# Row blocks of a graph network's first layer: one 512-KB transfer for two blocks instead of two of 256 KB

### What is the reference?

```python
def _L0_gnn_ref(x, W, U, w_scale):          # W = adj
    Ws = 0.5 * (W + jnp.swapaxes(W, -1, -2))
    A = jax.nn.sigmoid(U @ U.T)
    K = Ws * A[None, :, :]
    deg = jnp.maximum(K.sum(axis=-1), EPS)
    d = jax.lax.rsqrt(deg)
    K = K * d[:, :, None] * d[:, None, :]
    return w_scale * jnp.einsum('bnm,bmc->bnc', K, x)
...
    x = _layernorm(x + _L0_gnn_ref(x, adj, L0_gnn_U, L0_gnn_w_scale), axis=-1)
    x = _layernorm(x + _L1_gnn_ref(x, adj, ...), axis=-1)   # three hops: h = relu(adj @ (h @ W + b))
    x = _layernorm(x + _L2_gnn_ref(x, adj, ...), axis=-1)   # adj^T @ (x @ W) + b
    x = _layernorm(x + _L3_gnn_ref(x, adj, ...), axis=-1)   # (adj @ x + x) @ W + b, normalised
```

### Which lines change?

Two neighbouring row blocks of a stripe (q = 0 and 1, q = 2 and 3) come as one transfer of 512 KB with runs of 4 KB. It is issued at odd q, after the column block of that q, and waits until both slots have been used. One semaphore for each pair tells that it has landed; the units of both q wait for it. Tiles, column blocks and the arithmetic stay as they were.

```diff
--- before.py
+++ after.py
@@ -128,7 +128,7 @@
         u_step = sem("u_step")
         u_rounded = sem("u_rounded")
         col_in = sems("col_in", Q)
-        row_in = sems("row_in", Q)
+        row_in = sems("row_in", Q // 2)
         x_in_done = sem("x_in_done")
         turned = sems("turned", Q)
         uu_done = sems("uu_done", Q)
@@ -280,12 +280,16 @@
                     sp.dma_start(col_ring[:, q, :, :],
                                  adj[bass.ds(b, 1), q * W:(q + 1) * W, bass.ds(i * P, P)]
                                  .rearrange("a (t p) c -> p (a t) c", p=P)).then_inc(col_in[q], 16)
-                    for free, count in row_free:
-                        sp.wait_ge(free[q], count)
-                    sp.dma_start(row_ring[:, q, :], row_block(b, i, q)).then_inc(row_in[q], 16)
-
-            def row_block(b, i, q):
-                return adj[bass.ds(b, 1), bass.ds(i * P, P), q * W:(q + 1) * W].rearrange("a p c -> p (a c)")
+                    if q % 2:
+                        g = q // 2
+                        for free, count in row_free:
+                            sp.wait_ge(free[q - 1], count)
+                            sp.wait_ge(free[q], count)
+                        sp.dma_start(row_ring[:, 2 * g:2 * g + 2, :].rearrange("p q w -> p (q w)"), row_block(b, i, g))\
+                          .then_inc(row_in[g], 16)
+
+            def row_block(b, i, g):
+                return adj[bass.ds(b, 1), bass.ds(i * P, P), g * 2 * W:(g + 1) * 2 * W].rearrange("a p c -> p (a c)")
 
             for dst, src in ((ident, ident_in), (w1s, w1), (w2s, w2), (wouts, wout), (mask, mask_in)):
                 sp.dma_start(dst[:, :], src).then_inc(consts_in, 16)
@@ -793,7 +797,7 @@
 
                 i = jj * 2 + s
                 n = b * T + i
-                dve.wait_ge(row_in[q], (n + 1) * 16)
+                dve.wait_ge(row_in[q // 2], (n + 1) * 16)
                 dve.wait_ge(at_hi[q], n + 1)
                 if first and q == 0:
                     dve.wait_ge(l2_used, b * T - 1 + s + OPEN_L2)
```

### What does the profiler show before the change?

The page is one execution under the profiler, slowest core; times in us unless marked ns, Lnnn a source line. Parts: engine busy times, 40 slices in busy tenths (PEclk is TensorE's granted clock), DMA queues, the critical chain, the costliest instruction groups (busy, mean ns, idle before and its releaser), DMA issues.

```text
span 2782.8 us, 42678 instructions
## 1 busy us (share of the span) xinstructions
PE 2291.0 (82%) x11383; PEld 1091.3 (39%) x11460; DVE 1302.2 (47%) x2669; ACT 970.5 (35%) x1996; POOL 603.6 (22%) x596
## 2 busy tenths in 40 slices
PE   4799887998789887897879977799878998789830
PEld 2345343443335343443434533344433534344310
DVE  6921368113962159412692227811395215941159
ACT  5811256102751047311481125610274104831001
POOL 2400133100430024100341013400053002410035
PEclk9999998999999999999999999999998999999965
DMA  8900867026850559206690076703594055910531
GB/s 221 297 30 16 288 197 248 1 102 220 268 160 16 207 156 298 73 16 239 184 296 15 32 275 207 234 0 128 195 276 150 16 204 153 311 66 16 204 128 60
DMA packets 372586, 431.34 MB, mean 155 GB/s; under 512 B 21107, under 2 KB 284277, under 8 KB 355957
## 3 DMA queue, kind: packets, MB, share of 16 engines
q1 hardware_dynamic: 369760, 420.33, 45.6%
q10 hardware_dynamic: 2708, 9.44, 1.2%
HBM read 417.11 MB, written 12.58 MB: 154 GB/s over the span
## 4 chain that ended last, share of the span: by engine, by line
PE 60%; DMA 14%; DVE 9%; issue 8%; ACT 6%; POOL 2%; SPq 1%; ACTq 1%; DVEq 0%; POOLq 0%
PE acc L448 16%; PE acc L415 8%; PE acc L414 8%; PE acc L413 8%; DMA col_ring<-adj 7%; DMA pair<-adj 7%; PE side L350 4%; PE acc L361 4%; PE acc L470 4%; ACT gate L612 3%; PE side L404 2%; PE side L386 1%; DVE at L803 1%; PE acc L368 1%; ACT pair L618 1%
## 5 line engine op out<-in xcount | busy, mean ns | idle before, releaser
L448 PE MATMUL acc<-at,xs 128*128 (+1 forms) x2048 | 495.3, 402 | 75.4 <-DVE xs L896 63.5
L1179 POOL TENSOR_TENSOR pair<-pair,gate 128x512 f32<-128x512 f32 x256 | 325.3, 1271 | 908.3 <-DVE pair L802 880.5
L350 PE MATMUL side<-ident,col_ring 128*128 128x128 f32 x2048 | 340.2, 290 | 209.3 <-DVE at L803 117.0
L350 PEld LDWEIGHTS side<-ident,col_ring 128*128 128x128 f32 x2048 | 228.6, 145 | 484.4 <-DMA col_ring<-adj 237.9
L802 DVE TENSOR_TENSOR pair<-row_ring,side 128x512 f32<-128x512 f32 x512 | 350.2, 684 | 112.0 <-issue 58.0
L413 PE MATMUL acc<-at,pair 128*128 128x512 f16 (+1 forms) x1024 | 388.1, 379 | 0.0
L414 PE MATMUL acc<-at,pair 128*128 128x512 f16 (+1 forms) x1024 | 388.1, 379 | 0.0
L415 PE MATMUL acc<-at,pair 128*128 128x512 f16 (+1 forms) x1024 | 388.1, 379 | 0.0
L609 ACT ACTIVATE at<-side 128x512 f32 (+1 forms) x512 | 305.6, 597 | 228.7 <-PE side L350 212.7
L803 DVE TENSOR_TENSOR at<-side,at 128x512 f32 (+1 forms) x512 | 349.9, 683 | 0.0
L448 PEld LDWEIGHTS acc<-at,xs 128*128 (+1 forms) x2048 | 208.5, 102 | 337.2 <-DVE xs L896 65.5
(11 more groups left out here) (143 smaller groups left out, 1920.8 us busy)
## 6 DMA issues: line engine op xcount, KB each, us to landing
col_ring<-adj SPq DMA_DIRECT2D x512, 256.0 KB, 4.6
row_ring<-adj SPq DMA_DIRECT2D x512, 256.0 KB, 4.5
pair<-adj SPq DMA_DIRECT2D x64, 1024.0 KB, 7.8
row_ring<-adj SPq DMA_DIRECT2D x32, 1024.0 KB, 6.7
col_ring<-adj SPq DMA_DIRECT2D x32, 1024.0 KB, 7.5
x<-x_in SPq DMA_DIRECT2D x8, 512.0 KB, 5.7
x_all<-x ACTq DMA_DIRECT2D x8, 512.0 KB, 3.1
y_all<-y ACTq DMA_DIRECT2D x8, 512.0 KB, 3.6
```

What stands on the lines that cost most here:

```text
L350: mm = nc.tensor.transpose(turn[:, q % 2, t * P:(t + 1) * P], col_ring[:, q, t, :], ident[:, :])
L448: return nc.tensor.matmul(acc[:, c, :], xi, at_q(h, i, c), start=start, stop=stop)
L1179: nc.gpsimd.tensor_tensor(k, k, gate[:, 0, :], ALU.mult).then_inc(k_done[q], 1)
```

### How fast was the old version?

| | before |
|---|---|
| time, median of 3 runs | 2781.64 us (2777.25 to 2796.93) |
| the profiled execution | 2784.73 us, span 2782.8 us |
| TensorE busy | 82% of the span |
| VectorE, ScalarE busy | 47%, 35% |
| DMA | 431.34 MB, 372586 packets, mean 155 GB/s |
| column blocks `col_ring<-adj` | 512 of 256 KB, median 4.6 us to landing |
| row blocks `row_ring<-adj` | 512 of 256 KB, median 4.5 us to landing |
| `pair<-adj`, 8-KB runs, layer 3 | 64 of 1024 KB, median 7.8 us to landing |

### Faster or slower?

Change in run time: +2.4%.

| | before | after |
|---|---|---|
| median | 2780.84 us (2777.25 to 2796.93) | 2852.61 us (2846.10 to 2895.30) |
| profiled execution | 2784.73 us, span 2782.8 us | 2846.10 us, span 2844.3 us |

The ratio is 1.0239, with a 95% interval from 1.0186 to 1.0292: the change costs about 66 us (0.0239 x 2780.84), which puts the kernel at 2847 us. The execution of 2895.30 us ran at a lower granted clock and isn't in the ratio, so the ratio says more than the medians.

The account below looks back on a forecast made before the run. It took the DMA engines (share 1.00) and VectorE (67.04 of 72 us) as nearly full in the first layer's steady stretch. A 38 us stall against 15 us saved gave +23 us, 2805 us, range 2762 to 2850.

Parts of the forecast that it names:

- slower by over 1%: Outcome band for the whole kernel's time after the change, given a chance of 0.42.
- within 1%: Outcome band for the whole kernel's time after the change, given the highest chance, 0.46.
- the stall after its discount: VectorE's wait for the late row block in steady stripes: about 0.45 us of 0.64 kept, 38 us in all.
- a lateness of 0.64 us a stripe: First layer's steady stretch: block 2, requested at 431.85, lands at 436.45; VectorE needs it at 435.81.
- The undiscounted 54 us: Steady stretch, 8 graphs: 84 stripes times 0.64 us late, the cost if nothing gave way.
- the late request of the even block: Row requests: the even block is asked for only when the odd one has been used too; source of the 0.64 us.
- The pairs: Row requests in the steady stretch: blocks 2 and 3 taken as issued at 431.85, blocks 0 and 1 at 428.25.
- The other pair: Blocks 0 and 1 in the prediction, issued at 428.25: landing at 432.85 against a need at 432.81, on time.
- The saving by fewer packets: Steady-stretch DMA: 256 of 2560 packets fewer a stripe at about 11 ns, 0.18 us a stripe, 15 us in all.
- The rival theory: From the follow-up runs: the 512-KB transfer itself costs the time, by slower landing or column-block contention; no chance given.
- A DMA share of 1.00: First layer's steady stretch: the DMA engines' share, read as nearly full, together with VectorE at 67.04 of 72 us.

### Why was the prediction right in its direction and too small?

The main cause of the measured 66 us: with one transfer for two row blocks VectorE can't start a stripe's even unit until the odd block has landed too, and the odd block can be asked for only after the last use of its slot. Handoff from VectorE to the request, time to the start of unit 0, and the units 0 and 1 become one closed loop: 0.37 + 4.86 + 2.25 = 7.48 us on average over the steady stripes, where the same path took 0.17 + 4.12 + 2.42 = 6.71 before. One added wait in the kernel before, VectorE's even unit waiting for both blocks, with every transfer and request as it was, took 2830.0 us against 2781.5 (ratio 1.0183, 1.0143 to 1.0222): 48 us by the medians, 51 by the ratio. The later request of the even block is the smaller part, 25 us alone.

- **Direction and mechanism.** A slower kernel with VectorE stalled on a row pair was foreseen, and it came: VectorE's waits for row blocks went from 1.2 to 78.1 us, and 88 steady stripe intervals grew by 0.75 us each, 66 us. The forecast of 2805 us (+23) was a third of that. The measured ratio gives 2847 us, just inside the range that ended at 2850 us (the median of 2852.6 us lies just outside), and "slower by over 1%" had been put second to "within 1%".
- **The term that was too small: the stall after its discount.** The prediction read a lateness of 0.64 us a stripe, kept 0.45 us of it because landing would grow shorter with fewer bytes in flight, and set 15 us of savings against it. The stripes grew by 0.75 us. Nothing was there to discount: the landing of the pair of blocks 0 and 1 took 4.73 us on average, where block 1 had taken 4.54, though the DMA share fell from 1.00 to 0.93. And the handoff to the request grew from 0.17 to 0.37 us, a term that the prediction didn't have; why it grew was not tried.
- **The undiscounted 54 us lies near the 66 partly by luck.** Its 0.64 us came from a median landing of 4.6 us and two neighbouring stripes of 6.5 us. The stretch holds 10.5 stripes in 72 us, 6.86 us each. In the mean over the steady stripes before, VectorE started unit 0 only 0.41 us ahead of the landing of block 1. The growth of about 0.75 us is made up of those 0.41 us, 0.13 us from landing to start, 0.19 us of longer landing and 0.20 us of longer handoff, less 0.17 us by which the two units ran closer together.
- **The cost was put down to the wrong half.** The prediction's reason was the late request of the even block; that the even unit also has to wait for the odd block it did not say, and its arithmetic gives the same 0.64 us for either, since block 1 alone is asked for at the same moment. The late request alone (both requests after both uses and behind the odd column block, two transfers of 256 KB, each unit waiting for its own) took 2807.1 us, 25 us more than before. The joint landing alone cost 48 us by the medians, both together 80 us (2861.4 us) with 256-KB transfers throughout.
- **The pairs were misnamed.** The requests at 431.85 and 428.25 us in the trace before are those of blocks 1 and 3, not 3 and 1: an odd unit is the one followed by VectorE's multiplication. The lateness of 0.64 us is therefore that of the pair of blocks 0 and 1, and the profile after bears it out: 65 of VectorE's 78 us of waits for row blocks come ahead of unit 0. The other pair, which the prediction had on time, costs 13 us of waits ahead of unit 2. The degree's two small operations lie between units 0 and 1 and lengthen just that pair's loop.
- **The saving by fewer packets did not reach the time.** It was estimated at 15 us if VectorE could follow (with 256 packets fewer a stripe; 36,864 over 128 stripes are 288). The packet time of SyncE's queue (its share times the span) was 1297 us with the 4-KB runs against 1309 us in the run with the same requests in 2-KB runs, and 1260 against 1272 us between the two runs with second slots. Those 12 us are near the estimate, but not clear of other causes: the same 369,760 packets took from 1269 to 1309 us in the five kernels with 2-KB runs, by when they were asked for, and between before and after the packet time rose, from 1269 to 1297 us. The DMA engines had slack in the slower kernel, and a saving there had nothing to shorten while VectorE's loop set the pace.
- **The rival theory, that 512-KB transfers are slow in themselves, falls as main cause.** With 256-KB transfers and the waits of the change the loss was as large (2861.4 us); with 512-KB transfers, second slots and an earlier request only 0.41% remained. A smaller effect of the size, or of the order of the requests, on the landings is not excluded: in that last run the column blocks landed in 5.1 us (median), where they took 4.7 with 256-KB transfers and second slots.
- **TensorE's clock is not the cause.** The granted clock is 0.95 after and 0.96 before in the stretch, near the upper of its two levels in both, and 1.00 (from 395 to 465 us) in the 2830-us run with the one added wait, which was slower all the same.

The Trainium skill, page "DMA: Bandwidth & Descriptors", section "Rules for kernel authors", advises to coalesce many small transfers into a large one, with under 64 KB as the size where overhead dominates, and to issue a DMA early and wait on its semaphore late. The blocks here were of 256 KB already, and the second rule decided: joining two of them made one request later and one wait earlier, and the traces show 278 GB/s in the stretch where it had been 305. The section "Why a DMA increments its semaphore by 16 and not by 1" of the same page says that only the full count means that all data landed, which is why one transfer for two blocks can't release the first block by itself; the run of the change is in accord with it, VectorE starting both units only after the landing at 441.57 us.

### What carries over to other kernels?

Joining two transfers also joins their slots: the request waits for the last use of the later slot, and the first consumer for the last byte. In a ring with one slot for each block, write the loop down from the timeline (handoff, landing of the joint transfer, all the units from the first to the last of the pair) and compare it with the present period, both as means over many rounds and not from one pair of neighbours. If it is longer, the difference is paid every round; take nothing off it for a hoped-for shorter landing, which here grew. Look also at whether the first consumer now starts ahead of the second block's landing: here it did in 76 of 88 stripes, and the joint landing forbids each of those early starts. When a second slot is added, look at the issuing engine's order as well, since a free slot gains little while the request stands behind another wait: 2826.9 us with the request behind a column block's wait against 2792.4 us ahead of it, for the same slots and transfers.

### What did the runs show that was not expected?

- A DMA share of 1.00, which the prediction took for nearly full, was no limit. From 395 to 455 us, while all three kernels had blocks in flight, these are the lines of the kernel before, of the one with second slots and 256-KB transfers, and of the one with second slots and 512-KB transfers requested first:

```profile
395.00:455.00 60.00, 47.92 (x250) 21.20 (x254) 56.65 (x125) 49.41 (x109) 30.07 (x36) 0.99 0.99 304
395.00:455.00 60.00, 49.53 (x263) 21.71 (x261) 58.41 (x130) 50.55 (x111) 30.86 (x37) 1.00 1.05 323
395.00:455.00 60.00, 49.77 (x253) 21.59 (x254) 56.21 (x125) 48.87 (x108) 29.96 (x35) 0.97 1.00 311
```

  Transfers of the same size and runs moved 323 GB/s where they had moved 304, only by being asked for earlier. The share, which is a sum of packet times, passed 1 there.
- Second row slots made the kernel with 256-KB transfers 0.43% faster (2767.95 us), though VectorE had waited only 1.2 us for row blocks in the whole span before. TensorE's loads waited 129.8 us for column blocks there, where they had waited 237.9 us. Which part of the new waits brings that was not tried.
- Joint landing and late request together cost about the sum of what each costs alone (48 + 25 us against 80 us), although they act on the same wait. Why was not tried.
